# Attention scores as four 32-row tiles in plain fp32, with four heads turned, exponentiated and masked at once

### Which function is being tuned?

```python
xn = _layernorm(x)                      # x: (8, 512, 512)
x = x + attn(xn, Wq, Wk, Wv, Wo) + ffn(xn, router, experts, shared expert)

# attn
q, k, v = (proj(W) for W in (Wq, Wk, Wv))        # (B, 16, 512, 32)
q = q * cos + rotate_half(q) * sin               # k likewise
scores = einsum('bhqd,bhkd->bhqk', q, k) / sqrt(32)
scores = where(causal, -inf, scores)
out = einsum('bhqk,bhkd->bhqd', softmax(scores), v)
out = out.reshape(B, 512, 512) @ Wo.T
```

### Which lines change?

q and k are no longer split and stacked by head. After the rotation each tile of 128 rows is transposed as plain fp32, all 512 columns in four matmuls, between the projections, and ScalarE copies it to `turned`, where each head has 32 partitions. The scores of four heads are matmuls on 32 partitions each, in plain fp32, into four banks that are acquired together and announced by one count; the maximum is subtracted by a second, accumulating matmul of ones with the transposed shifts. ScalarE takes the exponentials of four heads in one instruction, GpSimd masks a block of four heads in one. The expert's gate and up matmuls are cut into three portions between the fills, and the expert's transposes move behind the next group's first fill. The rows `x` have a buffer of their own and are loaded earlier.

```diff
-        ring = [bank(f"ring{j}") for j in range(4)]
+        ring = ctx.enter_context(nc.psum_tensor("ring", [P, 4, 512], F32))
...
+        S_FILLS = ((3,), (2, 0), (1,))
+        T_FILLS = ((0,), (1, 3), (2,))
...
+            uses += s_uses(g, 0) + (v_use(2) + 3 * [PAD] if g == 0 else [])
+            uses += s_uses(g, 1) + (v_use(3) + 3 * [PAD] if g == 0 else [])
+            uses += s_uses(g, 2) + [(("shift", g), shift_in, g + 1)] + 3 * [PAD]
+            for fill in range(FILLS):
+                uses += t_uses(g, fill)
...
 # GpSimd
+                    for t in T_FILLS[fill]:
+                        view = prob[:, :, KOFF[t]:KOFF[t] + P]
+                        nc.gpsimd.affine_select(out=view, in_=view, compare_op=ALU.is_ge, fill=0.0, base=0,
+                                                pattern=[[0, GH], [1, P]], channel_multiplier=-1).then_inc(masked, 1)
...
 # ScalarE
+                    act.wait_ge(*full(i, "t", g, fill, GH - 1))
...
+                    nc.scalar.activation(prob[:, :, to:to + width], ring[:, :, 0:width], ACT.Exp, scale=SCALE)\
+                        .then_inc(exp_done, 1)
...
 # VectorE
+                def peaks(g, fill):
+
+                    dve.wait_ge(*full(i, "s", g, fill, GH - 1))
+                    n = FILLS * g + fill
+                    nc.vector.memset(idle[:, n:n + 1], 0.0)
                     for h in range(GH):
...
+                        for t, col, width in s_blocks(fill):
+                            part = bank_of("s", g, fill, h)[:, col:col + width]
                             last = nc.vector.tensor_tensor_reduce(
...
                         last.then_inc(s_read, 1)
...
 # TensorE
+                def turn(n):
+                    t, j = TILES[n]
+                    b = acquire("turn", n)
+                    pe.wait_ge(qk_ready, START + 2 * NT * i + n + 1)
+                    for g in range(NG):
+                        last = nc.tensor.transpose(b[:, g * P:(g + 1) * P], qk[:, n % 2, g * P:(g + 1) * P], ident[:])
+                    last.then_inc(ring_full, 1)
+
+                def scores(g, fill):
+
+                    for s, value in quad_released(i, "s", g, fill):
+                        pe.wait_ge(s, value)
+                    banks = [bank_of("s", g, fill, h) for h in range(GH)]
...
+                    for t, col, width in s_blocks(fill):
+                        for h, b in enumerate(banks):
+                            d = slice(HD * h, HD * (h + 1))
+                            last = nc.tensor.matmul(b[:, col:col + width], turned[d, 0, g, t * P:(t + 1) * P],
+                                                    turned[d, 1, g, 0:width], start=True, stop=True)
+                    last.then_inc(ring_full, 1)
+
+                def scores_t(g, fill):
...
+                    for t, col, width in t_blocks(fill):
+                        for h, b in enumerate(banks):
+                            d = slice(HD * h, HD * (h + 1))
+                            nc.tensor.matmul(b[:, col:col + width], turned[d, 1, g, t * P:(t + 1) * P],
+                                             turned[d, 0, g, S - width:S], start=True, stop=False)
+                        for h, b in enumerate(banks):
+                            d = slice(HD * h, HD * (h + 1))
+                            last = nc.tensor.matmul(b[:, col:col + width], ones_r[d, :],
+                                                    shift_rows[d, S - width:S], start=False, stop=True)
+                    last.then_inc(ring_full, 1)
...
+                project(*TILES[0])
+                for n in range(1, len(TILES)):
+                    project(*TILES[n])
+                    turn(n - 1)
                 project(0, 2)
+                turn(len(TILES) - 1)
+                project(1, 2)
...
-                stack(0)
                 for g in range(NG):
+                    next_pair = g + 1 < PAIRS or more
                     scores(g, 0)
                     if g:
+                        expert_turn(i, g)
                         sums(g - 1)
                     else:
-                        project(1, 2)
+                        project(2, 2)
                     scores(g, 1)
                     if g:
                         values(g - 1)
                     else:
-                        project(2, 2)
+                        project(3, 2)
                     scores(g, 2)
                     if g:
                         expert_down(g)
...
                     shifts(g)
                     if next_pair:
                         expert_rows(i, g + 1)
                     scores_t(g, 0)
                     if next_pair:
-                        expert_gate_up(i, g + 1)
+                        expert_gate_up(i, g + 1, range(2))
                     scores_t(g, 1)
-                    if g < NG - 1:
-                        stack(g + 1)
-                    if next_pair and g < NG - 1:
-                        expert_turn(i, g + 1)
+                    if next_pair:
+                        expert_gate_up(i, g + 1, range(2, 3))
+                    scores_t(g, 2)
+                    if next_pair:
+                        expert_gate_up(i, g + 1, range(3, 4))
```

More of the change, by code:

```diff
@@ L616, in stage_two @@
         xo = [sb(f"xo_{a}", [P, KC, S], F32R) for a in "hl"]
-        qk = sb("qk", [P, 2, NT, H])
+        x_rows = sb("x_rows", [P, NT, H])
+        qk = sb("qk", [P, 2, H])
         v = sb("v", [P, NT, H])
@@ L621, in stage_two @@
         t2 = sb("t2", [P, H])
-        parts = sb("parts", [P, 2, NT, GH, SPLIT], F32R)
-        stacks = [sb(f"stack_{a}", [P, GH, S], F32R) for a in "qk"]
+        turned = sb("turned", [P, 2, NG, S])
+        shift_rows = sb("shift_rows", [P, S], F32R)
+        ones_r = sb("ones_r", [P, P], F32R)
         prob = sb("prob", [P, GH, PW])
@@ L666, in stage_two @@
         now_set, added = count("now_set"), sem("added")
[L670 to L684, removed]
-        uses = [(("x", k), xo_lo, k + 1) for k in range(KC)]
[L689 to L696, removed]
@@ new lines, in stage_two, with s_blocks, t_blocks, v_use @@
+        T_FILLS = ((0,), (1, 3), (2,))
+        FILLS = len(S_FILLS)
+        def s_blocks(fill):
+            col = 0
+            for t in S_FILLS[fill]:
+                yield t, col, P * (t + 1)
+                col += P * (t + 1)
+        def t_blocks(fill):
+            col = 0
+            for t in T_FILLS[fill]:
+                yield t, col, P * (NT - t)
+                col += P * (NT - t)
+        TILES = [(t, j) for j in range(2) for t in range(NT)]
+        PAD = ((), None, 0)
+        def v_use(t):
+            return [(("v", t), v_ready, t + 1)]
@@ new lines, in qk_use, with turn_use, s_uses, t_uses @@
+        def qk_use(n):
+            return [(("qk", n), rope_read, n + 1)]
+        def turn_use(n):
+            return [(("turn", n), turn_ready, n + 1)]
+        def s_uses(g, fill):
+            return [(("s", g, fill, h), s_read, FILLS * GH * g + GH * fill + h + 1) for h in range(GH)]
+        def t_uses(g, fill):
+            return [(("t", g, fill, h), exp_done, FILLS * g + fill + 1) for h in range(GH)]
+        uses = [(("x", k), xo_lo, k + 1) for k in range(KC)]
+        uses += qk_use(0)
@@ L713, in stage_two, with quad_released @@
         number = {name: m for m, (name, _, _) in enumerate(uses)}
-        assert RING_N % 4 == 0
-        each = {xo_lo: KC, rope_read: 2 * NT, v_ready: NT, q_ready: NH, k_ready: NH, s_read: S_N * NG,
-                shift_in[1]: 2 * NG, exp_done: EXPS * 2 * NG, wo_ready: NT}
+        ring_count = {name: sum(1 for u in uses[:m + 1] if u is not PAD and u[0][-1] in ((GH - 1,) if u[0][0] in "st" else (u[0][-1],)))
+                      for name, m in number.items()}
+        FULLS = ring_count["wo", NT - 1]
+        assert RING_N % 4 == 0 and number["s", 0, 0, 0] % 4 == 0 and number["t", 0, 0, 0] % 4 == 0
+        each = {xo_lo: KC, rope_read: 2 * NT, v_ready: NT, turn_ready: 2 * NT, s_read: FILLS * GH * NG,
+                shift_in: NG, exp_done: FILLS * NG, wo_ready: NT}
         def bank_of(*name):
-            return ring[number[name] % 4]
+            return ring[:, number[name] % 4]
         def full(i, *name):
-            return ring_full, START + RING_N * i + number[name] + 1
+            return ring_full, START + FULLS * i + ring_count[name]
         def released(i, *name):
[L728 to L731, removed]
-            return s, START + each[s] * i + value
+            m = number[name] - 4
+            while m >= 0 and uses[m] is PAD:
+                m -= 4
+            if m < 0:
+                return wo_ready, START + NT * i + m + 4 + 1
+            _, s, value = uses[m]
+            return s, START + each[s] * i + value
+        def quad_released(i, *name):
+            last = {}
+            for h in sorted(range(GH), key=lambda h: released(0, *name, h)[1]):
+                s, value = released(i, *name, h)
+                last[s.name] = s, value
+            return list(last.values())
```

(182 more changed lines are left out.)

72 lines of the change are left out of this document (19 added, 53 removed).

### What did one profiled run look like?

How to read it: one execution, slowest core, us unless ns; L and a number is a source line. 1 busy time by engine, 2 the same in 40 slices (tenths; PEclk the granted TensorE clock), 3 DMA queues, 4 the chain that set the end, 5 groups by cost and what they waited for, 6 DMA issues and landing times.

```text
span 1542.8 us, 25957 instructions
## 1 busy us (share of the span) xinstructions
PE 1431.6 (93%) x8680; PEld 979.2 (63%) x8680; DVE 1010.6 (66%) x2722; ACT 490.2 (32%) x905; POOL 516.3 (33%) x1000
## 2 busy tenths in 40 slices
PE   5999999698999999999999998999999999999995
PEld 4777777574557655765666566656765576667553
DVE  6777777663875686568656855685668466847682
ACT  2222122112351443135313531353135214431532
POOL 0454444542340343035212521252125213421421
PEclk9989999889999999999999999999999999999997
DMA  6232323244674357335733663366337534752532
GB/s 210 90 109 82 123 82 123 71 127 154 208 249 120 93 191 250 70 96 191 247 70 96 205 233 69 96 211 227 73 102 234 195 74 137 235 169 63 161 113 34
DMA packets 140093, 219.28 MB, mean 142 GB/s; under 512 B 18641, under 2 KB 86225, under 8 KB 139937
## 3 DMA queue, kind: packets, MB, share of 16 engines
q1 hardware_dynamic: 123824, 191.88, 35.8%
q0 software_dynamic: 16144, 25.74, 9.1%
HBM read 183.90 MB, written 33.98 MB: 141 GB/s over the span
## 4 chain that ended last, share of the span: by engine, by line
PE 54%; issue 18%; DVE 3%; ACT 2%; DMA 1%; POOL 1%; DVEq 0%; SPq 0%; POOLq 0%; ACTq 0%
PE ring L1157 8%; PE ea L1134 6%; PE ring L57 6%; PE ring L1237 5%; PE eb L1134 5%; PE ring L1172 5%; PE ring L1186 5%; PE sum_bank L1202 5%; PE o_bank L1202 5%; PE eb L1222 4%; DVE stack_q L1104 2%; ACT stack_q L972 1%; ACT prob L945 1%; DMA wgu<-in_w_up 1%; PE ea L1142 1%
## 5 line engine op out<-in xcount | busy, mean ns | idle before, releaser
L810 POOL TENSOR_TENSOR pool_idle<-pool_zero 128x1 f32<-128x1 f32 x296 | 68.8, 232 | 814.1 <-PE ea L1124 352.8
L1035 DVE CUSTOM_DVE_ANT_0 ring<-ring,mask 128x512 f32<-128x512 f32 (+3 forms) x512 | 234.4, 519 | 55.1 <-issue 55.1
L945 ACT ACTIVATE prob<-ring 128x512 f32<-128x512 f32 x320 | 163.4, 613 | 0.1
L57 PE MATMUL ring<-w_h,xo_h 128*128 128x512 f32 x384 | 155.7, 406 | 2.8 <-DVE xo_l L1058 1.4
L57 PE MATMUL ring<-w_h,xo_l 128*128 128x512 f32 x384 | 152.2, 396 | 0.0
L57 PE MATMUL ring<-w_l,xo_h 128*128 128x512 f32 x384 | 152.1, 396 | 0.0
L77 POOL DMA_INDIRECT slots<-entry,row_u x128 | 135.3, 1057 | 37.3 <-issue 36.5
L1042 DVE RECIPROCAL t<-sum_bank 128x512 f32<-128x512 f32 x32 | 107.4, 3358 | 59.8 <-PE sum_bank L1202 59.1
L1186 PE MATMUL ring<-stack_q,stack_k 98*128 98x512 f32 (+3 forms) x512 | 118.6, 350 | 19.5 <-ACT stack_q L972 10.1
L1157 PE MATMUL ring<-ident,parts 128*96 128x128 f32 x1024 | 123.6, 274 | 8.4 <-POOL parts L857 6.6
L1186 PEld LDWEIGHTS ring<-stack_q,stack_k 98*128 98x128 f32 x512 | 82.2, 188 | 69.0 <-issue 23.5
(11 more groups left out here) (161 smaller groups left out, 2615.0 us busy)
## 6 DMA issues: line engine op xcount, KB each, us to landing
wgu<-in_w_gate SPq DMA_DIRECT2D x64, 768.0 KB, 6.7
wgu<-in_w_up SPq DMA_DIRECT2D x64, 768.0 KB, 8.2
wdn<-in_w_down SPq DMA_DIRECT2D x64, 768.0 KB, 6.0
x_in<-in_x SPq DMA_DIRECT2D x8, 1024.0 KB, 6.0
xn_rows<-xn SPq DMA_DIRECT2D x8, 1024.0 KB, 4.3
out_rows<-y_out SPq DMA_DIRECT2D x32, 256.0 KB, 2.0
qk<-xn_rows SPq DMA_DIRECT2D x8, 1024.0 KB, 12.2
out_rows<-wo_out POOLq DMA_DIRECT2D x8, 1024.0 KB, 10.1
```

What stands on the lines that cost most here:

```text
L57: last = nc.tensor.matmul(out, left(a, c), right(b, c), start=(m == 0), stop=(m == len(terms) - 1))
L945: nc.scalar.activation(to, scores, ACT.Exp, scale=SCALE).then_inc(exp_done, 1)
L1035: last = nc.vector.tensor_tensor_reduce(out=part, in0=part, in1=mask[:, S - width:S], scale=1.0, scalar=-3e38, op0=ALU.add, op1=ALU.max, a ...
```

### How long did it take before?

| what | value |
|---|---|
| median of 3 runs | 1544.41 us (1540.26 to 1545.42) |
| profiled execution, span | 1542.8 us |
| TensorE busy | 1431.6 us, 93% |
| VectorE busy | 1010.6 us, 66% |
| GpSimd busy | 516.3 us, 33% |
| ScalarE busy | 490.2 us, 32% |
| granted TensorE clock, by slices | 0.8 to 0.9 or more |

### What did the forecast say?

TensorE was taken to bound the second stage. Per sequence, -11.5 us from transposes and -3 from scores, less about 8 given back, made -6.5; times eight, about -50 us: 1,495 us, between 1,450 and 1,550.

### What happened to the run time?

Change in run time: +0.96%.

The change makes the kernel about 1% slower: 1557.33 us against 1543.81 us, ratio 1.0096 (95% interval 1.0068 to 1.0124). That is clear of the noise, but less than the 2% from which a change counts as slower. Forecast were 1,495 us, 1,450 to 1,550.

What follows compares the result with a forecast made beforehand.

Steps and rivals of the forecast that it cites:

- The work taken off TensorE: Second stage, TensorE: fewer transposes, -11.5 us a sequence net, and cheaper scores, -3 us a sequence.
- Turning q and k with all heads at once: TensorE transposes: 15.5 us a sequence removed, about 4.0 us added, net -11.5 us a sequence.
- The scores: Four 32-row tiles side by side: scores 2.6, transposed ones with shift 3.6 us a group; -3 us a sequence.
- The rival that was named: Row tiles' weight loads run one after another, unhidden: 3.5 us more a group, about 1,605 us; slower overall had chance 0.18.
- what is given back: Scores to shift and second exponential: 2.5 us a group at most, together about -8 of the gain a sequence.
- less in the first group: First group of a sequence: claimed to give back less than the 2.5 us a group at most; no separate size.
- The mechanism: Four banks filled and freed together, so VectorE's maxima, 7.3 us a group, no longer overlap the filling.
- Later groups: Scores to shift in a group: about 12.2 us instead of 10.35, from three fills, VectorE between them and gate latency.
- the 2.5 us that were priced: Most given back per group: longer scores to shift plus a 0.7 us wait for the second exponential.

### Why was the prediction wrong?

Forecast were 1,495 us and -6.5 us a sequence; measured were 1557.3 us and, in the second sequence, +4.8 us.

**The work taken off TensorE was forecast nearly right.** Turning q and k with all heads at once was to save 11.5 us a sequence; the transposes of q and k went from 123.6 to 38.3 us over eight sequences, 10.7 us a sequence. The scores were to cost 2.6 and 3.6 us a group as row tiles; their busy time is 96.1/32 = 3.0 us, and the transposed ones with the shift take 1.31 + 1.31 + 0.76 = 3.4 us from the first start to the next step. Against 3.25 and 3.7 us before, that is about 2.2 us a sequence less, where 3 were forecast. TensorE's busy time fell by 69 us and not by eight times these 13: part of the difference is the lower clock (the projections of q, k and v, the same work, took 467.9 us in place of 460.0), and the rest was not taken apart.

**The rival that was named did not come.** It had the weight loads of the row tiles run one after another, at 1,605 us. The page of the profile after has 1,024 of these loads, of 0.183 us each, for the scores, in 43.9 us: about four at a time. Four heads of scores, 5,120 columns, take 1.14 + 1.15 + 0.71 = 3.0 us, and the four column tiles of the sums take 2.36 us for as many. The Trainium skill, "TensorE: Matmul & The Clock Gate", Part 3, says that matmuls on different row groups run at the same time; the trace agrees with these 3.0 us.

**The step that failed is the size of what is given back**: "about -8" us a sequence, and "less in the first group". Together 13 us were taken off (10.7 by the transposes, about 2.2 by the scores), and the second sequence grew by 4.8 us, so about 18 us came back. The mechanism was the one named (four banks filled and freed together, so that VectorE's maxima no longer overlap the filling); it was priced for a later group, and the first was assumed, without a sum, to be better off.

- Later groups: from the scores to the shifts 12.42 us, forecast 12.2, and 10.35 before. Here the estimate held. The whole group gave back a little more than the 2.5 us that were priced: without its transposes (3.7 us) it took 21.1 us before and takes 23.5 to 23.6 now, with scores that cost 0.55 us less, so about 3 us, and 3.6 in group 3. Only groups 1 and 2 gain by the transposes that went from between the groups (24.8 to 23.6 us); group 3 had none behind it and grew from 20.9 to 24.0.
- First group: 14.8 to 16.4 us from the scores to the shifts in the second to seventh sequence, though a 2.8 us projection had moved out of it; before, 12.1. It gave back about 8 us: without its transposes and that projection it took 26.75 - 3.7 - 2.8 = 20.2 us before, and 28.03 now. The two projections that are left there were to hide VectorE. They take banks of the same four, so a projection waited 0.88 and 0.99 us for a maximum, and the next fill 0.78 and 0.76 us for ScalarE's copy of the projection. The shifts waited 2.27 us more, because the projection that had moved away no longer covers the last maxima.

**The main cause of the slowdown is that TensorE, VectorE and ScalarE now take turns on the four shared banks.** TensorE's waits until the maxima, exponentials or values had been read out of one of these banks went from 7.6 to 77.0 us over the kernel. Three runs bear it out. With the last two value projections put into the idle banks of the sums and values, at the same work, the kernel took 1527.3 us in place of 1557.3. With the maxima cut to 128 columns the changed kernel fell by 38 us, and the kernel before, with the same cut, by 3: there the maxima were hidden. With both edits it took 1487.2 us. The Trainium skill, "TensorEngine Tiling (Array Packing)", Performance Considerations, warns that tiling speeds up TensorE but not the emptying of PSUM. The trace agrees: the four tiles fill 512 columns each in 1.14 us, and VectorE reads them in four pieces that start 0.65 us apart, 2.6 us in all.

**The place of the expert's transposes is not the cause.** TensorE waits 19.0 us there for the expert's gate; with the expert's transposes moved behind the second fill this fell to 1.8 us, but the sums then waited 17.5 us for the masks, and the time was 1558.0 us. The cutting of the gate and up matmuls into portions was not tested by itself.

**The clock has a part, and the forecast had no term for it.** Behind such waits TensorE ran at half rate for a few microseconds: in 30 us around a first group the granted clock was 0.89. Over the whole span it was 0.966 after the change and 0.975 before. That leaves out 0.034 of 1555.3 us and 0.025 of 1542.8, which is 53 and 39 us. So an estimate of what the lower clock added, counted as if TensorE had been busy all that time, is 14 us: little beside the 82 us of new idle time, but as much as the whole slowdown of 13.5 us. With the maxima cut and the projections in other banks it was 1.00 in the fourth to seventh sequence and 0.99 in the second and third, with the same 10.6 us from the scores to the shifts of the first group in all six; so the waits alone do not settle when the clock falls, and no run held the clock fixed.

**A gain was overlooked**: the kernel before stops at the head of five of its sequences and the changed one does not (last section). Without that the change would be about 17 us worse.

### What carries over to other kernels?

When a change makes several buffers one unit, count for each stage who fills the unit and who empties it, and keep other work out of it where you can: here the projections that needed one of its banks hid nothing, they lengthened the row of turns. Price such a change in the first and the last group of a round by themselves: here the estimate for a middle group held, and the first group gave back more than twice as much. A wait that the profile names may stand in front of another as long, and moving work out of its way then gains nothing, as it did with the 19.0 us for the expert's gate.

### What was not expected?

The clock falls within one group. TensorE in order of time in the changed kernel: a projection's matmuls of 512 columns start 0.23 us apart, and 0.43 us apart after the wait of 0.88 us, which is the lower of the two levels, 1.2 GHz. The second fence is the stretch around: its length, the busy time of TensorE, its weight loads, VectorE, ScalarE and GpSimd, the granted clock, the DMA share and GB/s.

```profile
963.81 0.40 PE L55 MATMUL ring<-w_l,xo_h 128*128 128x512 f32 x1
964.05 0.39 PE L55 MATMUL ring<-w_h,xo_l 128*128 128x512 f32 x1
...
967.23 0.50 PE L55 MATMUL ring<-w_h,xo_h 128*128 128x512 f32 x1 [0.88 <-DVE peak L1011]
...
968.38 0.63 PE L55 MATMUL ring<-w_h,xo_h 128*128 128x512 f32 x1
968.81 0.63 PE L55 MATMUL ring<-w_l,xo_h 128*128 128x512 f32 x1
```

```profile
959.00:989.00 30.00, 23.54 (x130) 15.18 (x132) 9.60 (x41) 6.01 (x9) 5.99 (x12) 0.89 0.11 18
```

The kernel before loses time at the head of five of its sequences. Transposing the rows, it stops in the middle of the 16 transposes, with no semaphore to wait for; the kernel after does not. In order of time, before and then after:

```profile
1080.25 0.54 PE L1246 MATMUL ring<-ident,qk 128*128 128x128 f32 x3 [0.26 <-ACT wo_out L992]
1083.17 1.64 PE L1246 MATMUL ring<-ident,qk 128*128 128x128 f32 x13 [2.38 <-issue]
```

```profile
1081.48 1.96 PE L1213 MATMUL ring<-ident,x_rows 128*128 128x128 f32 x16 [0.28 <-ACT wo_out L982]
```

In these five sequences the first projection starts 7.1 to 10.1 us after the first transpose, and 4.6 us after it in the changed kernel: 40.6 - 5 x 4.6 = about 17.5 us in all. They are the second to sixth round of a loop, so it looks like the loading of instructions: of the two queues that load them, the one that moved 47 packets before moved 17 after, and in the stretch of these five sequences 23 before and none after. The kernel before with shorter maxima has the stop as well, and none of the four variants of the changed kernel has it. No run tested the loading by itself, and what in the change removes the stop stays open.
